# Two spiking layers of a transformer kernel: the normalisation inside the layer, first products two columns ahead of the second

## The chip, the core and the metric

The kernel runs on one core of one Trainium2 chip. PE multiplies (PEld loads its weights), DVE, ACT and POOL are the vector, scalar and GpSimd engines, SP issues the DMAs. The metric is the device time of one execution in microseconds (us); a median of several runs stands for a kernel.

## The reference, cut to what matters

The model has six parts in this order: mixture of experts, linear attention, mixture of experts, **spiking layer**, softmax attention, **spiking layer**. The stream x has 4096 tokens of 256 numbers. A spiking layer adds half of this to x, from the layer norm of x:

```python
h = jnp.square(jax.nn.relu(jnp.einsum('bsd,fd->bsf', x, W_fc)))     # 256 -> 1024
y = jnp.einsum('bsf,df->bsd', h, W_proj)                             # 1024 -> 256
def step(mem, _):
    reset = spike_fn(mem - THRESHOLD)                                # 1.0; spike_fn(u) = u > 0
    mem_new = BETA * mem + y - reset * THRESHOLD                     # 0.9
    return (mem_new, spike_fn(mem_new - THRESHOLD))
_, spks = jax.lax.scan(step, jnp.zeros_like(y), None, length=5)
return jnp.sum(spks, axis=0) / 5
```

Both layers use the same two weight matrices. All of it is float32.

## The kernel before, in words

x stays in SBUF as 32 tiles of 128 tokens. A product of float32 quality is made of three products of the type fp32r: each operand is split in a rounded first part and the rest (x1 and x2 of the normed tokens, h1 and h2 of the squares, first and second of a weight matrix), and first×first, first×second and second×first are added up.

A spiking layer is two stages, with a barrier of all engines between them.

`stage_norm` (L115) loads both matrices whole. POOL makes their first parts (L142) and rests (L144). Meanwhile DVE takes the statistics of all 32 tiles (`dve_stats`, L72 to L87, with one root on ACT, L94), and then the tiles go round a ring of four: DVE normalises (L99), PE turns the tile (L190), ACT writes x1 (L181), DVE writes the rest x2 (L166).

`stage_spikes` (L665) goes through eight groups `g` of four tiles, 512 tokens. The 1024 hidden features are eight columns `f` of 128, in two halves of four. For each half PE makes four **up** blocks (L713, six matmuls each into `hp`) and then four **down** blocks (L725, twelve matmuls each into `yp`, which gathers over all eight columns). ACT makes of each `hp` the relu `r` (L748), its square `h` (L751) and the rounded square `h1` (L753); POOL makes `h2` = h - h1 (L771), for which the down block waits (`h_split`). After the eighth column ACT copies `yp` to `y` (`copy_y`, L740). The down blocks of the next group wait for that copy (`y_ready`), and the copy waits until DVE has done with the y before it (`y_free`).

DVE runs the **neuron chain** of a group on tiles of 128x1024: `first` (L783, the first comparison), then four times `decay` (L786), `reset` (L790) and `count` (L795), then `add_to_x` (L800), 14 steps in all (`L = 14`, counted by the semaphore `neuron`), each waiting for the one before. DVE has no other work in this stage, and all engines run loops (`Fori`) over g. In the last layer SP stores four tiles behind each chain (L698).

Of the kernel before, what the change touches and what calls it, by code (L numbers as in the profile page):

```python
# [5 lines left out]
P = 128  # L6
# [106 lines left out]


def stage_norm(nc, core, stage, x1, x2, weights):  # L115

    T, x = core["T"], core["x"]  # L120
    RING = 4
    G = T // RING
    with ExitStack() as ctx:
        s = Scope(nc, ctx, stage)
        ln = stats_buffers(s, T)
        xn = s.sb("xn", [P, RING, D])
        tr = [s.ps(f"tr{k}", [P, DC, P]) for k in range(RING)]
        xn_ready, tr_done = s.sem("xn_ready"), s.sem("tr_done")
        x1_done, x2_done = s.sem("x1_done"), s.sem("x2_done")
        weights_in, part1_done = [s.sem(f"weights_in{n}") for n in range(len(weights))], s.sem("part1_done")  # L130
        block = ctx.enter_context(nc.Block())

        @block.sync
        def _(sp):
            for n, (dst, src, _, _) in enumerate(weights):
                sp.dma_start(dst[:, :], src).then_inc(weights_in[n], 16)

        @block.gpsimd
        def _(pool):
            for n, (raw, _, part1, part2) in enumerate(weights):  # L140
                pool.wait_ge(weights_in[n], 16)
                pool.tensor_copy(part1[:, :], raw[:, :]).then_inc(part1_done, 1)  # L142
                pool.wait_ge(part1_done, n + 1)
                pool.tensor_tensor(part2[:, :], raw[:, :], part1[:, :].bitcast(F32), ALU.subtract)  # L144

        def tiles(eng, step):

            for k in range(RING):
                step(0, k, "first")
            with eng.Fori(0, G - 2) as i:  # L150
                for k in range(RING):
                    step(i + 1, k, "inside")
            for k in range(RING):
                step(G - 1, k, "last")

        @block.vector
        def _(dve):
            dve_stats(dve, x, T, ln)
            for k in range(RING):
                dve_normalise(dve, xn[:, k, :], x, ln, k).then_inc(xn_ready, 1)  # L160

            def step(n, k, position):
                t = n * RING + k

# [21 lines left out]
        def _(pe):  # L186
# [6 lines left out]
            for k in range(RING):  # L193
                transposes(k, k)
# [1787 lines left out]
```

## Time and profile before

| | us |
|---|---|
| median of 3 runs (lowest to highest) | 3869.24 (3861.09 to 3877.82) |
| the profiled execution | 3871.11 |
| its span | 3869.3 |
| first spiking layer, from its first DMA to its last DVE step | 1477.1 to 1757.2 |
| second spiking layer, the same | 3584.1 to 3865.3 |

From the page:

```profile
PE 3330.0 (86%) x26777; PEld 2149.2 (56%) x26777; DVE 2438.8 (63%) x3404; ACT 1991.3 (51%) x3906; POOL 1031.0 (27%) x840
...
PE   5999729997899935886389999999999999999786
DVE  6343343334533335886288888888788888882688
POOL 2666541111466664660100000000000000000364
PEclk8999859997899966998669999999899999999799
...
L771 POOL TENSOR_TENSOR spikes_h<-spikes_h 128x512 fp32r<-128x512 f32 x128 | 267.0, 2112 | 218.5 <-ACT spikes_h L753 218.5
L725 PE MATMUL spikes_yp<-spike_first,spikes_h 128*128 128x256 f32 x1024 | 213.7, 294 | 47.9 <-POOL spikes_h L771 46.3
```

The first line gives each engine's busy time over the whole program. The next four cut the span in 40 slices of 96.7 us; a digit is the busy share in tenths, or the granted clock of PE. The spiking layers lie in slices 16 to 19 and 38 to 40 (counted from one), where DVE and POOL are busy together. The last two lines are groups of instructions: busy time in all, mean ns of one, and the engine's idle time before them with what ended it. In the rows further down, `L` with a number is a line of the kernel before.

### The profile page before, as it was taken

Reading aid. Unit: us, or ns where it says so; the run is one execution under the profiler, and the core shown is the slowest. Engines: PE = TensorE matmul, PEld = TensorE weight load, DVE = VectorE, ACT = ScalarE, POOL = GpSimd, SP = SyncE. Lnnn points to the kernel's source line nnn. Section 1 sums busy time; section 2 is a strip of 40 time slices with the busy share of each in tenths; the row PEclk is TensorE's granted clock in tenths of the full one; section 3 lists DMA queues with packets and bytes.
Section 4 is the critical chain, followed back from the end, with each engine's and each line's share of the span. In section 5 each row is a group of like instructions: output and inputs, shape, how many; then the busy total and the mean of one; then the engine's idle time right before and its main releaser. Section 6 shows DMA issues by size and latency. Waiting matters only on the chain. (4 is left out here: it accounts for less than half of the span.)

```text
span 3869.3 us, 73507 instructions
## 1 busy us (share of the span) xinstructions
PE 3330.0 (86%) x26777; PEld 2149.2 (56%) x26777; DVE 2438.8 (63%) x3404; ACT 1991.3 (51%) x3906; POOL 1031.0 (27%) x840
## 2 busy tenths in 40 slices
PE   5999729997899935886389999999999999999786
PEld 3899629996689933773233434343334343435575
DVE  6343343334533335886288888888788888882688
ACT  2455312222345513552037777777677777776453
POOL 2666541111466664660100000000000000000364
PEclk8999859997899966998669999999899999999799
DMA  5355420000145531003300010000010101000000
GB/s 196 123 173 174 129 74 1 0 0 12 54 149 174 175 102 45 0 0 118 100 14 22 14 22 14 22 15 22 11 26 10 27 10 27 2 2 4 22 22 22
DMA packets 121523, 206.02 MB, mean 53 GB/s; under 512 B 18832, under 2 KB 76048, under 8 KB 120720
## 3 DMA queue, kind: packets, MB, share of 16 engines
q1 hardware_dynamic: 108944, 168.56, 13.6%
q0 software_dynamic: 12288, 33.57, 2.7%
q8 instruction: 184, 3.01, 0.3%
q14 instruction: 107, 0.88, 0.1%
HBM read 127.61 MB, written 73.92 MB: 52 GB/s over the span
## 5 line engine op out<-in xcount | busy, mean ns | idle before, releaser
L1774 DVE TENSOR_REDUCE soft4h_top<-soft4h_ap 128x2 f32<-128x1024 f32 (+3 forms) x1152 | 1270.5, 1133 | 256.0 <-PE soft4h_ap L1586 167.0
L1732 ACT ACTIVATE soft4h_p<-soft4h_st 128x512 f32<-128x512 f32 (+3 forms) x2304 | 1172.9, 560 | 381.2 <-PE soft4h_st L1649 200.7
L1649 PE MATMUL soft4h_st<-soft4h_qs,soft4h_ks 50*128 50x512 f32 (+3 forms) x2304 | 788.5, 443 | 2.9 <-issue 2.9
L1586 PE MATMUL soft4h_ap<-soft4h_ks,soft4h_qs 48*128 48x512 f32 (+3 forms) x2304 | 724.2, 447 | 66.9 <-DMA soft4h_ks<-soft_qk_parts 42.1
L1681 PE MATMUL soft4h_op<-soft4h_p,soft4h_vh 128*17 128x256 f32 (+1 forms) x8704 | 712.6, 382 | 8.8 <-ACT soft4h_op_sb L1742 7.3
L1649 PEld LDWEIGHTS soft4h_st<-soft4h_qs,soft4h_ks 50*128 50x128 f32 x2304 | 341.7, 186 | 491.2 <-ACT soft4h_p L1732 361.9
L633 DVE TENSOR_TENSOR experts_h<-experts_h 128x512 fp32r<-128x512 f32 x248 | 212.4, 870 | 400.5 <-ACT experts_h L607 400.5
L1586 PEld LDWEIGHTS soft4h_ap<-soft4h_ks,soft4h_qs 48*128 48x128 f32 x2304 | 320.9, 190 | 125.6 <-DVE soft4h_top L1774 73.3
L554 PE MATMUL experts_yp<-moe_first,experts_h 128*128 128x256 f32 x1984 | 367.6, 283 | 0.0
L771 POOL TENSOR_TENSOR spikes_h<-spikes_h 128x512 fp32r<-128x512 f32 x128 | 267.0, 2112 | 218.5 <-ACT spikes_h L753 218.5
L1681 PEld LDWEIGHTS soft4h_op<-soft4h_p,soft4h_vh 128*17 128x17 f32 x8704 | 151.7, 95 | 293.8 <-ACT soft4h_p L1732 148.0
L554 PEld LDWEIGHTS experts_yp<-moe_first,experts_h 128*128 128x128 f32 x1984 | 310.1, 189 | 0.7
L554 PE MATMUL experts_yp<-moe_second,experts_h 128*128 128x256 f32 x992 | 278.5, 281 | 0.0
L725 PE MATMUL spikes_yp<-spike_first,spikes_h 128*128 128x256 f32 x1024 | 213.7, 294 | 47.9 <-POOL spikes_h L771 46.3
L1556 POOL TENSOR_TENSOR soft_o_all<-soft4h_og,soft4h_rden 128x128 f32<-128x128 f32 (+1 forms) x64 | 25.8, 404 | 830.6 <-DVE soft4h_og L1797 830.4
L606 ACT ACTIVATE experts_h<-experts_hp 128x512 f32<-128x512 f32 x248 | 148.5, 599 | 187.7 <-PE experts_hp L547 187.7
L1545 POOL TENSOR_TENSOR soft4h_neg_parts<-soft4h_neg,soft4h_zero 128x8 fp32r<-128x8 f32 x64 | 12.8, 200 | 757.6 <-DVE soft4h_neg L1778 757.6
L725 PEld LDWEIGHTS spikes_yp<-spike_first,spikes_h 128*128 128x128 f32 x1024 | 166.4, 190 | 77.0 <-POOL spikes_h L771 68.0
L547 PE MATMUL experts_hp<-experts_xb,moe_first 128*128 128x512 f32 x736 | 202.4, 396 | 4.3 <-DVE experts_xb L638 4.3
L554 PEld LDWEIGHTS experts_yp<-moe_second,experts_h 128*128 128x128 f32 x992 | 187.4, 189 | 0.7
L516 POOL DMA_INDIRECT slots_x<-moe_xn,moe_slot x128 | 128.0, 1000 | 147.6 <-POOLq L31 109.2
L547 PEld LDWEIGHTS experts_hp<-experts_xb,moe_first 128*128 128x128 f32 x736 | 135.1, 188 | 34.2 <-DVE experts_xb L638 4.7
(235 smaller groups left out, 4983.9 us busy)
## 6 DMA issues: line engine op xcount, KB each, us to landing
moe_raw<-in_up SPq DMA_DIRECT2D x48, 512.0 KB, 3.5
moe_raw<-in_dn SPq DMA_DIRECT2D x48, 512.0 KB, 3.6
experts_xr<-slots_x SPq DMA_DIRECT2D x46, 512.0 KB, 4.6
slots_y<-moe_xn SPq DMA_DIRECT2D x46, 512.0 KB
soft_qk_parts<-soft4p_parts SPq DMA_DIRECT2D x32, 512.0 KB, 2.7
soft4h_qs<-soft_qk_parts SPq DMA_DIRECT2D x384, 32.0 KB
slots_x<-route_blank SPq DMA_DIRECT2D x23, 512.0 KB, 13.8
soft4h_ks<-soft_qk_parts SPq DMA_DIRECT2D x128, 64.0 KB
```

What stands on the lines that cost most here:

```text
L516: pool.indirect_dma_start(slots_x[:, :], at, xn[:, t, :], None).then_inc(scattered, 16)
L547: mm = pe.matmul(hp[f][:, :], w[:, c * F + f * P:c * F + (f + 1) * P], v[c], start=(k == 0), stop=(k == 5))
L554: mm = pe.matmul(yp[t // 2][:, t % 2, :], a[:, f, t * P:(t + 1) * P], b[:, f * D:(f + 1) * D], start=(f == 0 and k == 0), stop=(f == FT - ...
L606: act.activation(h[:, f, :], hp[f][:, :], ACT.Silu)
L633: dve.tensor_tensor(h2[:, f, :], h[:, f, :], h1[:, f, :].bitcast(F32), ALU.subtract).then_inc(h_split, 1)
L725: mm = pe.matmul(yp[:, t, 0:D], a[:, f, t * P:(t + 1) * P], b[:, at:at + D], start=(half == 0 and f == 0 and k == 0), stop=(half == 1 and ...
L771: pool.tensor_tensor(h2[:, f % HT, :], h[:, f % HT, :], h1[:, f % HT, :].bitcast(F32), ALU.subtract).then_inc(h_split, 1)
L1586: return pe.matmul(ap[slot][:, h, 0:width], qs[k][b:b + KA, t * P:(t + 1) * P], ks[k][b:b + KA, c * N:c * N + width], start=True, stop=c ! ...
L1649: mm = pe.matmul(bank[h][:, lo:N], ks[k][b:b + KS, kt * P:(kt + 1) * P], qs[k][b:b + KS, g * N + lo:(g + 1) * N], start=True, stop=not dia ...
L1681: mm = pe.matmul(op[strip:strip + M, lo:HN], vh[k][:, kt, h, :], p[i % P_RING][:, h, qh * HN + lo:(qh + 1) * HN], start=(kt == 0), stop=(i ...
L1732: act.activation(p[i % P_RING][:, h, lo:N], st[(2 * i + h) % ST_RING][:, lo:N], ACT.Exp, scale=SCALE).then_inc(m["exp_done"], 1)
L1774: dve.reduce_max(top[g % 2][:, :, t % TG, c:c + 1], ap[slot][:, :, 0:width], AX_X).then_inc(m["a_free"], 1)
```

## The change

`stage_norm` is gone, and `stage_spikes` does its work too. The matrices are loaded and split in halves; the first parts are made by ACT (`cast`), the rests by POOL. Statistics are taken in three parts: tiles 0 to 3, 4 to 7, 8 to 31. PE makes the up block of a column two columns ahead of its down block, over the border of a group too; `hp` has three buffers for four, the fourth (`trp`) takes the turned tiles. While a group runs, the four tiles of the next are turned and written to x1 and x2, and those of the one after it normalised. ACT scales the count (`scale_count`) into the tile `leak`, for which the chain's last step, the addition to x, waits (`part_done`); the count goes to and fro between two buffers. The loops are written out.

```diff
-                        stage_norm(nc, core, f"norm{n}", x1, x2, weights)
@@ PE @@
+            def transposes(t):
+                pe.wait_ge(xn_ready, t + 1)
+                if t >= TT:
+                    pe.wait_ge(x2_done, t)
...
+            def up(g, f):
+                n = g * FT + f
+                if f == 0:
+                    pe.wait_ge(x2_done, (g + 1) * TT)
+                if g == 0 and f % HT == 0:
+                    pe.wait_ge(split_done, f // HT + 1)
+                if n >= UT:
+                    pe.wait_ge(act_done, n + 1 - UT)
...
+            def down(g, f):
+                n = g * FT + f
+                if g == 0 and f % HT == 0:
+                    pe.wait_ge(split_done, f // HT + 3)
+                if f == 0 and g:
+                    pe.wait_ge(y_ready, g)
+                pe.wait_ge(h_split, n + 1)
...
+            for g in range(G):
+                for f in range(FT):
+                    if f == 0:
+                        up(g, 2)
+                        up(g, 3)
+                    elif 2 <= f < FT - 2:
+                        up(g, f + 2)
+                        if g + 1 < G:
+                            transposes((g + 1) * TT + f - 2)
+                    elif f >= FT - 2 and g + 1 < G:
+                        up(g + 1, f - FT + 2)
+                    down(g, f)
@@ ACT @@
+            def cast(n):
+                act.wait_ge(weights_in[n], 16)
+                raw, _, first, _ = halves[n]
+                act.activation(first, raw, ACT.Copy).then_inc(cast_done, 1)
...
+            def copy_y(g):
+                act.wait_ge(h_used, (g + 1) * FT)
+                if g:
+                    act.wait_ge(y_free, g)
                 act.activation(y[:, :, :], yp[:, :, 0:D], ACT.Copy).then_inc(y_ready, 1)
+            def scale_count(g):
+                act.wait_ge(neuron, g * L + L - 1)
+                act.activation(leak[:, :, :], spk[(STEPS - 1) % 2][:, :, :], ACT.Copy, scale=0.5 / STEPS).then_inc(part_done, 1)
+            for part in range(2):
+                std_of(act, *PARTS[part], ln, part, core["cols"][:, 0:1])
+            cast(0)
+            for t in range(TT):
+                turned_out(t)
+            for n in range(1, 4):
+                cast(n)
+            squares(0, 0)
+            squares(0, 1)
+            for g in range(G):
+                for f in range(FT):
+                    if f == 0:
+                        if g:
+                            copy_y(g - 1)
+                        squares(g, 2)
+                        squares(g, 3)
+                        if g == 0:
+                            std_of(act, *PARTS[2], ln, 2, core["cols"][:, 0:1])
...
+                if g:
+                    scale_count(g - 1)
@@ POOL @@
+            for n, (raw, _, first, second) in enumerate(halves):
+                pool.wait_ge(cast_done, n + 1)
+                pool.tensor_tensor(second, raw, first.bitcast(F32), ALU.subtract).then_inc(split_done, 1)
@@ DVE @@
             def add_to_x(g):
-                return dve.scalar_tensor_tensor(out=xg, in0=spk[:, :, :], scalar=0.5 / STEPS, in1=xg,
-                                                op0=ALU.mult, op1=ALU.add)
+                dve.wait_ge(part_done, g + 1)
+                return dve.tensor_tensor(xg, xg, leak[:, :, :], ALU.add)
...
+            stats_of(dve, x, *PARTS[0], ln, 0)
+            for t in range(TT):
+                normalise(t)
+            stats_of(dve, x, *PARTS[1], ln, 1)
+            for t in range(TT):
+                rest(t)
+                normalise(TT + t)
+            stats_of(dve, x, *PARTS[2], ln, 2)
+            for g in range(G):
+                done = 0
+                for k in range(TT):
+                    if g:
+                        neuron_steps(g - 1, done, 3 + 2 * k)
+                        done = 3 + 2 * k
+                    if g + 1 < G:
+                        rest((g + 1) * TT + k)
+                        normalise((g + 2) * TT + k)
+                if g:
+                    neuron_steps(g - 1, done, L)
+            neuron_steps(G - 1, 0, L)
```

On PE, in the middle of a group, the kernel before had up blocks in a row and then down blocks in a row (`hp` and `yp` are the results, REGISTER_ALU counts the loop):

```order
L713 MATMUL spikes_hp<-spike_xT,spike_first 128x512 x4
L713 MATMUL spikes_hp<-spike_xT,spike_second 128x512 x2
L708 REGISTER_ALU
L713 MATMUL spikes_hp<-spike_xT,spike_first 128x512 x4
L713 MATMUL spikes_hp<-spike_xT,spike_second 128x512 x2
L718 REGISTER_ALU
L721 REGISTER_ALU
L725 MATMUL spikes_yp<-spike_first,spikes_h 128x256
```

Now, at columns 2 to 5 of a group, one up block and two transposes stand between two down blocks:

```order
L699 MATMUL spikes_yp<-spike_first,spikes_h 128x256
L686 MATMUL spikes_hp<-spike_xT,spike_first 128x512 x4
L686 MATMUL spikes_hp<-spike_xT,spike_second 128x512 x2
L671 MATMUL spikes_trp<-core_ident,spikes_xn 128x128 x2
L699 MATMUL spikes_yp<-spike_first,spikes_h 128x256
L699 MATMUL spikes_yp<-spike_second,spikes_h 128x256
```

What moved: a down block no longer follows the squares of its own half at once, and PE turns tiles (`trp`) inside a group.

On DVE the neuron chain stood alone, one step behind the other (ISA and REGISTER_ALU belong to loop and semaphores):

```order
L783 TENSOR_SCALAR spikes_spk<-spikes_y 128x1024
L811 ISA
L786 SCALAR_TENSOR_TENSOR spikes_leak<-spikes_y 128x1024
L811 REGISTER_ALU
L790 SCALAR_TENSOR_TENSOR spikes_mem<-spikes_y,spikes_leak 128x1024
L811 REGISTER_ALU
L795 SCALAR_TENSOR_TENSOR spikes_spk<-spikes_mem,spikes_spk 128x1024
```

Now, from the end of one group's chain into the next:

```order
L828 TENSOR_TENSOR core_x<-core_x,spikes_leak 128x1024
L810 TENSOR_SCALAR spikes_spk<-spikes_y 128x1024
L813 SCALAR_TENSOR_TENSOR spikes_leak<-spikes_y 128x1024
L817 SCALAR_TENSOR_TENSOR spikes_mem<-spikes_y,spikes_leak 128x1024
L801 TENSOR_TENSOR spike_xT<-spikes_trp,spike_xT 128x2x128
L99 TENSOR_SCALAR spikes_xn<-core_x,spikes_ln_mean,spikes_ln_rstd 128x256
L822 SCALAR_TENSOR_TENSOR spikes_spk<-spikes_mem,spikes_spk 128x1024
L813 SCALAR_TENSOR_TENSOR spikes_leak<-spikes_mem,spikes_y 128x1024
```

What moved: a rest (L801) and a normalisation (L99) stand behind three steps, and three more pairs each behind two further steps.

## Rows read from the trace of the kernel before

**Rows 1.** the windows of the first spiking layer: busy us (x instructions) by engine, granted clock.

```profile
1477.00:1518.00 41.00, 20.23 (x64) 9.64 (x64) 39.35 (x103) 13.90 (x34) 12.72 (x4) 0.50 0.14 51
...
1518.00:1758.00 240.00, 195.78 (x1152) 166.46 (x1152) 179.51 (x112) 114.86 (x200) 133.52 (x64) 0.96 0.00 0
```

**Rows 2.** the timeline of ACT: start us, us, engine, line, operation, tiles [idle before].

```profile
1543.68 1.03 ACT L740 ACTIVATE spikes_y<-spikes_yp 128x1024 f32<-128x1024 f32 x1 [3.24 <-PE spikes_yp L725]
...
1600.88 0.60 ACT L748 ACTIVATE spikes_r<-spikes_hp 128x512 f32<-128x512 f32 x1 [0.36 <-PE spikes_hp L713]
...
1602.05 0.62 ACT L753 ACTIVATE spikes_h<-spikes_r 128x512 fp32r<-128x512 f32 x1
...
1738.93 1.02 ACT L740 ACTIVATE spikes_y<-spikes_yp 128x1024 f32<-128x1024 f32 x1 [5.69 <-PE spikes_yp L725]
...
3651.78 1.03 ACT L740 ACTIVATE spikes_y<-spikes_yp 128x1024 f32<-128x1024 f32 x1 [3.24 <-PE spikes_yp L725]
```

**Rows 3.** the timeline at the two layers' starts, and a row of the DMA issues.

```profile
1477.08 0.35 SPq L136 DMA_DIRECT2D spike_raw<-in_fc  x1
...
1477.43 10.55 DVE L72 BATCH_NORM_STATS2 norm_ln_raw<-core_x  x32 [3.61 <-PEq L31]
...
1488.55 1.91 DVE L77 TENSOR_TENSOR norm_ln_tmp<-norm_ln_raw 128x32 f32<-128x32 f32 x1
...
1490.47 4.50 POOL L144 TENSOR_TENSOR spike_second<-spike_raw,spike_first 128x2048 fp32r<-128x2048 f32 x1
...
1490.62 4.38 DVE L80 TENSOR_SCALAR norm_ln_mean<-norm_ln_tmp 128x32 f32<-128x32 f32 x1
...
1496.10 1.38 DVE L99 TENSOR_SCALAR norm_xn<-core_x,norm_ln_mean,norm_ln_rstd 128x256 f32<-128x256 f32 x4
...
spike_raw<-in_proj SPq DMA_DIRECT2D x1, 1024.0 KB, 7.0
...
3584.05 0.35 SPq L136 DMA_DIRECT2D spike_raw<-in_fc  x1
```

**Rows 4.** the timeline of DVE, a middle group and the first layer's last.

```profile
1600.55 0.69 DVE L783 TENSOR_SCALAR spikes_spk<-spikes_y 128x1024 f32<-128x1024 f32 x1 [4.07 <-ACT spikes_y L740]
...
1603.80 2.20 DVE L795 SCALAR_TENSOR_TENSOR spikes_spk<-spikes_mem,spikes_spk 128x1024 f32<-128x1024 f32 x1
...
1740.72 1.22 DVE L786 SCALAR_TENSOR_TENSOR spikes_leak<-spikes_y 128x1024 f32<-128x1024 f32 x1
...
1755.96 1.23 DVE L800 SCALAR_TENSOR_TENSOR core_x<-spikes_spk,core_x 128x1024 f32 x1 [0.15 <-DVE spikes_spk L795]
```

**Rows 5.** POOL in the timeline; L771's durations by source line (min, median, max).

```profile
955.53 2.34 POOL L288 TENSOR_TENSOR moe_second<-moe_raw,moe_first 128x1024 fp32r<-128x1024 f32 x1
...
1602.82 8.76 POOL L771 TENSOR_TENSOR spikes_h<-spikes_h 128x512 fp32r<-128x512 f32 x4 [5.20 <-ACT spikes_h L753]
...
L771 POOL TENSOR_TENSOR spikes_h<-spikes_h x128: 1290/2257/2273, 1524.1 to 3843.0; 128x512 fp32r<-128x512 f32 x128
```

**Rows 6.** the timeline of PE, up products, a down block, two transposes.

```profile
1600.60 1.07 PE L713 MATMUL spikes_hp<-spike_xT,spike_first 128*128 x4
...
1601.96 1.07 PE L713 MATMUL spikes_hp<-spike_xT,spike_first 128*128 x4
...
1732.76 0.39 PE L725 MATMUL spikes_yp<-spike_first,spikes_h 128*128 128x256 f32 x1 [0.53 <-POOL spikes_h L771]
...
1734.18 0.28 PE L725 MATMUL spikes_yp<-spike_first,spikes_h 128*128 128x256 f32 x1
...
3561.48 0.38 PE L1846 MATMUL soft4o_trp<-core_ident,soft_o_all 128*128 128x128 f32 x2
```

**Rows 7.** the waits of 1518 to 1758 us: waiter, awaited, us in total, times, longest.

```profile
PE spikes_yp L725 <- POOL spikes_h L771: 23.1, 49, 0.5
```

**Rows 8.** the timeline of DVE and POOL in an expert stage.

```profile
1114.18 2.72 POOL L523 TENSOR_TENSOR moe_second<-moe_raw,moe_first 128x1024 fp32r<-128x1024 f32 x1
...
1114.57 1.27 DVE L638 TENSOR_TENSOR experts_xb<-experts_tr,experts_xb 128x512 fp32r<-128x512 f32 x2
```

More of the change, by code:

```diff
@@ L112, in load_x @@
                 sp.dma_start(core[name][:, :], const_dram[name]).then_inc(const_in, 16)
[L115 to L163, printed above, removed]
-                dve.wait_ge(x1_done, t + 1)
-                dve.tensor_tensor(x2[:, :, bass.ts(t, P)], tr[k][:, :, :],
-                                  x1[:, :, bass.ts(t, P)].bitcast(F32), ALU.subtract).then_inc(x2_done, 1)
-                if position != "last":
-                    dve_normalise(dve, xn[:, k, :], x, ln, t + RING).then_inc(xn_ready, 1)
-            tiles(dve, step)
-        @block.scalar
-        def _(act):
-            act_std(act, ln, core["cols"][:, 0:1])
-            def step(n, k, position):
-                t = n * RING + k
-                act.wait_ge(tr_done, t + 1)
-                act.activation(x1[:, :, bass.ts(t, P)], tr[k][:, :, :], ACT.Copy).then_inc(x1_done, 1)
-            tiles(act, step)
-        @block.tensor
-        def _(pe):
-            def transposes(t, k):
-                pe.wait_ge(xn_ready, t + 1)
-                for c in range(DC):
-                    mm = pe.transpose(tr[k][:, c, :], xn[:, k, c * P:(c + 1) * P], core["ident"][:, :])
-                mm.then_inc(tr_done, 1)
-            for k in range(RING):
-                transposes(k, k)
-            def step(n, k, position):
-                t = n * RING + k
-                pe.wait_ge(x2_done, t + 1)
-                if position != "last":
-                    transposes(t + RING, k)
-            tiles(pe, step)
@@ L690, in stage_spikes, with turned @@
         block = ctx.enter_context(nc.Block())
-        if out_dram is not None:
-            @block.sync
-            def _(sp):
+        halves = []
+        for (raw, src, first, second), c in ((fc, DC), (pj, 1)):
+            for half in range(2):
+                halves.append(tuple(w.rearrange("p (c n) -> p c n", c=c)[:, :, half * (DC * F // c // 2):(half + 1) * (DC * F // c // 2)]
+                                    for w in (raw[:, :], src, first[:, :], second[:, :])))
+        def turned(t):
+            return [trp, *hp][t][:, 0:DC * P] if t < TT else trp[:, 0:DC * P]
@@ new lines, in _ @@
+            for t in range(TT):
+                transposes(t)
+            up(0, 0)
+            up(0, 1)
+            for g in range(G):
[10 more added lines that the diff above has]
+                    down(g, f)
```

188 lines of the change are left out of this document (110 added, 78 removed).

## The prediction

> **What bounds the kernel now.** The page came first: 3869.3 us of span, and 3871.1 us for that same execution, 1.9 us above the median of 3869.2. Everything below is worked out against 3871.1. The change touches only the two spiking layers, so I looked at them alone, by windows. The first has a normalising stage of 41 us, in which PE is granted only its lower level (0.50), and then 240 us of products in which PE is busy 196, DVE 180, POOL 134 [rows 1]. No engine is full, so waits decide.
>
> Next came ACT's rows. `copy_y` marks the groups of four tiles: the first at 1543.68, the eighth at 1738.93, so seven periods of 27.9 us [rows 2]. From the layer's start (1477.08) to the first copy is 66.6 us, in the second layer 67.7 [rows 2, 3]. From the first copy to the last neuron step (1757.2) is 213.5 [rows 2, 4]. A layer is these two pieces.
>
> Then DVE. In the last group, with POOL done, the copy and the chain's first step take 1.79 us (1738.93 to 1740.72: 1.06 and 0.73), each further step 1.27 (twelve from 1740.72 to 1755.96), and the chain without the copy 17.2. In a middle group steps also take 2.20 [rows 4]. The same is seen on POOL: L771 takes 1.29 alone but 2.26 in the median, four in 8.76 [rows 5]. A DVE step and a POOL subtraction that meet pass one after the other: the pair costs 2.23, so each meeting costs DVE 0.97. In before, PE pays for it: a column's up products are 1.36, its down products 1.42+0.12=1.54 with the fill after a wait and 1.44 in a row (twelve at 0.12) [rows 6], but the down blocks come at POOL's pace of 2.2 and PE waits for L771 again and again, 23.1 us in 49 waits [rows 7], beside the fill of each half while PE has nothing to multiply.
>
> **The change part by part.** Four edits: no stage of its own for the norm; up products two columns ahead; x2 and normalisation woven into the neuron chain; the last scaling handed from DVE to ACT with a wait each way.
>
> *Start of a layer* (us after its first DMA). DVE starts at 0.35. Statistics of one tile cost 10.55/32=0.33 [rows 3], of four 1.3. The small steps behind them and the root on ACT took 8.1 us before (1488.0 to 1496.10), of which L80, beside POOL's L144, took 4.4 and L77 1.9; 1.8 is left, and POOL is idle there now. A normalisation is 1.38/4, some 0.33 at their pace [rows 3], a rest half of L638's 0.64 [rows 8]. So: 4 tiles 1.7, small steps 3.5, four normalised 4.8, next four and their root 7.9. ACT makes the first cast behind that second root, at 7.5; the weights are there (the slower of both loads landed 7.0 after issue [rows 3]). A cast of half a matrix has 1024 columns a partition, as `copy_y` has: 1.05 [rows 2]. Turned tiles, 0.42 each: 8.6 to 10.3; three casts to 13.5. DVE alternates rest and normalisation from 9.0; x2 of group 0 is there at 11.4. PE multiplies from 11.4: first column some 2.3 at the lower clock (twice 1.36 at most), three more at 1.36: 17.9. POOL has four splits at 2.34 [rows 5]: the first 8.6 to 11.0, then 11.4 to 18.3; only then its first L771, done at 19.6, which the first down block awaits. ACT is held meanwhile by the root of the last 24 tiles: DVE has their statistics at 11.7+7.9=19.6, and its small steps now meet up to three L771: 24.0. ACT's fifth column runs 24.0 to 25.7. From there PE goes on nearly without gaps: downs 0 and 1 to 22.5, up 4 to 23.9, and per column 1.36+1.44+0.25 (two transposes, between 0.2 and the 0.38 of [rows 6]); up of group 1 waits for x2 of group 1 at 35.6; its last down ends at 41.3. First copy: 41.3, against 66.6 and 67.7. Gain 25.3+26.4=51.7. This is the term that moves the time.
>
> *Steady group*, counted from its copy C. PE: down 0 from 1.1, down 1 to 4.0, up 4 to 5.4, transposes to 5.6. ACT is at column 4 until 7.2 (a column is 1.67 a piece, 1.8 with its end [rows 2]), then turns tile 0 by 7.6. DVE has its three steps behind it at about 5.3 and waits: the first rest starts at 7.6. From there, in order: four rests and normalisations 4×0.66=2.6; steps 3 to 12, ten at 1.26=12.6; ACT's scaling with both handovers 1.1; the addition 1.26; release 0.2. That is 25.4 with no meeting at all. PE's own work is 8×(1.36+1.44)+4×0.25=23.4, and its last down of the walk ends at 24.9. So the neuron chain ends last, and `copy_y` (with PE's next down blocks behind `y_ready`, ACT's next columns behind the copy) waits for `y_free`.
> Meetings: of eight L771 two fall before the first rest. Six are left. Laid out one by one against the steps, they cost 0.3, 0.5, 0.5, 1.0 (two meet the same pair), 0.2 and 0.2: 2.7, since a meeting that begins in mid-step costs DVE only the rest of POOL's turn. Bounds: none, 25.4; all six at 1.25, 32.9; six at the seen 0.97, 31.2. I take the laid-out 28.1, which lies next to the 27.9 of now: the woven-in work eats what the earlier up products give.
> The first period is 1.5 longer, since PE has not run ahead (29.6); five follow at 28.1, one of them 1.1 shorter, having no normalisation; the seventh has no rests: 19.5+6×0.97=25.3 (floor 19.5). The tail is now 17.2 plus the copy 1.05 plus the scaling 1.1=19.4. Sum 29.6+140.5-1.1+25.3+19.4=213.7, against 213.5. Nothing is won or lost here in my value.
>
> *Count in two buffers*: same instruction, no cost. *Addition* as tensor-tensor instead of with a scalar: same elements, nothing. *Output stores*: still behind the last step, as before. Four loads for two: same bytes, landed before they are used.
>
> Sum: 3871.1 - 51.7 + 2×0.2 = 3819.8; on the median's footing 3818. I state 3820.
>
> **A rule weighed.** The normalisation L99 is a tensor-scalar from one SBUF tile; in every one of its rows it meets no POOL work, so the trace doesn't show whether it must wait. Its pace, 256 columns in 0.33, is that of single rate; L783, 1024 columns in 0.69, runs at twice that [rows 3, 4]. L80, also a tensor-scalar, began at 1490.62, just behind POOL's L144 at 1490.47, and ended with it: 4.38 us for 32 columns [rows 3]. The rest L801 reads PSUM and one SBUF tile; L638, the same form, kept to 0.64 apiece while L523 ran on POOL [rows 8]. The sum has neither waiting.
> The Trainium skill (SBUF — State Buffer, "Who interferes with whom") says that VectorE and GpSimd share one pair of ports as an exclusive lock, taken by a vector instruction with two SBUF inputs or in a two-port mode, and that tensor_scalar can enter such a mode. By that rule the rest is free, and the normalisation may wait; the rows on the steps (2.20 for 1.27) agree with the lock. What a waiting L99 makes of the time is the second case below.
>
> **The rivals.**
> *The normalisation waits for POOL.* For: L80 did. Against: its single-rate pace. Three normalisations at the start then wait out splits 0 to 2; x2 of group 0 comes at 16.9, the last statistics at 26.6, the root and ACT's fifth column 5 later. In a steady group it costs about another 0.8. Two layers: 2×(5+6×0.8)=20: 3840.
> *PE sets the pace.* If meetings cost nearly nothing, the period is 25.4 to 26 and the seventh 20 to 23. Then 2×(6×2.5+3)=36 less: 3785. For: ACT's two handovers leave gaps in which L771 passes free. Against: steps of 2.20 in every group now.
> *The chain pays for each meeting in full (slower side).* A DVE step that comes just behind POOL's start waits its whole turn, 1.25 (L771 alone, less its own start). Six such meetings in each of six periods, 32.9: 6×4.8, and 1.7 in the seventh, against the 25.9 won: 3881. It decides from a period of 28.1+25.9/6=32.4. Against: in before six steps of 2.20 cost 0.97 each, not 1.25. At 31, seen cost on all six, two thirds of the gain at the start are lost (2×6×2.9=35): 3855, no change within 0.5%.
> *The change doesn't do what it says*: if PE started its products no earlier, the first copy would stay at 66; only the root of the last 24 tiles holding ACT could do that, and it would have to be 20 us late. I give it nothing.
>
> **How the numbers follow.** Faster or slower by 0.5% is 19 us, about what a measurement here can tell from no change. My sum 0.55 (3820, own range 3803 to 3838), waiting normalisation 0.17 (3840), PE's pace 0.13 (3785), about 31 us a period 0.09 (3855), full price 0.06 (3881). Faster by over 0.5% (under 3850): the first three and a little of the fourth, 0.86. Within: 0.09. Slower: 0.05. The range of 3788 to 3850 leaves out the full price, most of the 31-us case and half of PE's.
>
> **What would show it.** Right: the first `copy_y` 40 to 43 us after the layer's first DMA; periods of 27 to 29; in them DVE nearly full, and ACT's `copy_y` released by DVE's addition, not by PE; L801 at 0.33 to 0.42 even beside POOL; one wait of DVE for ACT's first turned tile per group, and PE idle once per group before the next group's first up block. Wrong: a first copy past 46, L99 rows over 0.5 us, periods under 26 or over 30, or `copy_y` released by PE's down products.

## The result and the profile after

| | us |
|---|---|
| before, median of 17 runs (lowest to highest) | 3867.07 (3857.68 to 3884.01) |
| after, median of 17 runs | 3851.10 (3839.48 to 3872.53) |
| ratio, 95% interval | 0.9958, 0.9943 to 0.9973 |
| the profiled execution of after, its span | 3848.99, 3847.2 |

The change made the kernel 16 us faster, 0.4%. The forecast was 3820, with a range of 3788 to 3850. The time lies 31 us above the forecast and 1 us outside the range, and its gain is inside the bound that the prediction called no change. The direction was right; two thirds of the gain were not there.

From the page of the kernel after: busy time, and the groups that answer to L771 and L725.

```profile
PE 3295.1 (86%) x26777; PEld 2145.2 (56%) x26777; DVE 2419.8 (63%) x3432; ACT 2017.6 (52%) x3934; POOL 958.8 (25%) x840
...
L793 POOL TENSOR_TENSOR spikes_h<-spikes_h 128x512 fp32r<-128x512 f32 x128 | 201.2, 1572 | 258.6 <-ACT spikes_h L743 210.5
L699 PE MATMUL spikes_yp<-spike_first,spikes_h 128*128 128x256 f32 x1024 | 216.7, 297 | 18.0 <-ACT spikes_y L749 15.8
```

What the change set out to do shows in the last two lines. PE no longer waits for POOL before its down blocks: 47.9 us of idle time, nearly all for POOL, have become 18.0, mostly for ACT's `copy_y`. POOL's subtraction fell from 2.11 to 1.57 us in the mean, so it meets fewer DVE steps.

The layers, by the starts of `copy_y` (L749) and of the layer's first DMA; the rows of before are [rows 2 to 4]:

| us | before | predicted | after, layer 1 | after, layer 2 |
|---|---|---|---|---|
| start to first copy | 66.6, 67.7 | 41.3 | 45.3 | 45.7 |
| first period | 27.9 | 29.6 | 30.4 | 31.9 |
| second to fifth | 27.9 | 28.1 | 30.8 each | 30.8 each |
| sixth, seventh | 27.9 | 27.0, 25.3 | 29.9, 25.4 | 28.3, 25.4 |
| last copy to the end | 18.3 | 19.4 | 19.3 | 19.3 |
| whole layer | 280.1, 281.2 | 255.0 | 273.6 | 273.9 |

Both layers together went from 561.3 to 547.5: 13.8 us less. The other 8 us between the two profiled executions lie in stages that are the same code; the medians differ by 16. The start won 21.3 and 22.0, and the rest of the layer gave back 14.8 and 14.7. Against the forecast each layer is on average 18.8 us too long: 4.2 at the start, 14.7 in the periods, and the tail is 0.1 shorter. So two steps failed.

**The start.** The timeline of DVE, POOL and PE in the first layer of after, and L99's rows by source line (min, median, max in ns).

```profile
1480.46 1.86 DVE L99 TENSOR_SCALAR spikes_xn<-core_x,spikes_ln_mean,spikes_ln_rstd 128x256 f32<-128x256 f32 x1
...
1482.58 2.10 DVE L99 TENSOR_SCALAR spikes_xn<-core_x,spikes_ln_mean,spikes_ln_rstd 128x256 f32<-128x256 f32 x1
...
1489.32 7.93 DVE L583 BATCH_NORM_STATS2 spikes_ln_raw<-core_x 128x6 f32<-128x256 f32 x24
...
1479.83 9.43 POOL L788 TENSOR_TENSOR spike_second<-spike_raw,spike_first 128x1024 fp32r<-128x1024 f32 x4 [13.84 <-ACT spike_first L725]
...
1487.42 2.08 PE L686 MATMUL spikes_hp<-spike_xT,spike_first 128*128 128x512 f32 x4 [10.02 <-DVE spike_xT L801]
...
L99 DVE TENSOR_SCALAR spikes_xn<-core_x,spikes_ln_mean,spikes_ln_rstd x64: 396/861/2122, 1475.0 to 3759.3; 128x256 f32<-128x256 f32 x64
```

Each of the four normalisations beside POOL's splits takes 1.9 to 2.1 us where 0.33 had been counted. The statistics of the last 24 tiles start 17.2 us after the layer's start; by the prediction they should have ended at 19.6. PE waits for the fourth rest, L801, which stands behind three of these normalisations on DVE: its first up block starts at 15.3 instead of 11.4. From there to the first copy 30.0 us pass, and 29.9 had been summed, though in other parts (the down blocks begin at 22.3, not 19.6). So the late start of PE makes the loss here.

**A middle group**, with its copy C at 1578.61. First the timeline of ACT, then that of DVE, then that of PE.

```profile
1578.61 1.02 ACT L749 ACTIVATE spikes_y<-spikes_yp 128x1024 f32<-128x1024 f32 x1 [1.65 <-DVEq L845]
...
1601.46 0.60 ACT L736 ACTIVATE spikes_r<-spikes_hp 128x512 f32<-128x512 f32 x1 [5.54 <-PE spikes_hp L686]
...
1605.06 0.60 ACT L736 ACTIVATE spikes_r<-spikes_hp 128x512 f32<-128x512 f32 x1 [1.82 <-PE spikes_hp L686]
...
1606.75 1.04 ACT L753 ACTIVATE spikes_leak<-spikes_spk 128x1024 f32<-128x1024 f32 x1
1609.44 1.02 ACT L749 ACTIVATE spikes_y<-spikes_yp 128x1024 f32<-128x1024 f32 x1 [1.65 <-DVEq L845]
```

```profile
1586.34 0.42 DVE L801 TENSOR_TENSOR spike_xT<-spikes_trp,spike_xT 128x256 fp32r<-128x256 f32 x1 [2.48 <-ACT spike_xT L729]
1586.68 0.88 DVE L99 TENSOR_SCALAR spikes_xn<-core_x,spikes_ln_mean,spikes_ln_rstd 128x256 f32<-128x256 f32 x1
...
1590.20 1.04 DVE L99 TENSOR_SCALAR spikes_xn<-core_x,spikes_ln_mean,spikes_ln_rstd 128x256 f32<-128x256 f32 x1
...
1592.41 2.20 DVE L822 SCALAR_TENSOR_TENSOR spikes_spk<-spikes_mem,spikes_spk 128x1024 f32<-128x1024 f32 x1
...
1596.43 2.18 DVE L817 SCALAR_TENSOR_TENSOR spikes_mem<-spikes_mem,spikes_leak 128x1024 f32<-128x1024 f32 x1
1598.54 0.41 DVE L801 TENSOR_TENSOR spike_xT<-spikes_trp,spike_xT 128x256 fp32r<-128x256 f32 x1
...
1602.96 1.23 DVE L822 SCALAR_TENSOR_TENSOR spikes_spk<-spikes_mem,spikes_spk 128x1024 f32<-128x1024 f32 x1
1607.89 1.40 DVE L828 TENSOR_TENSOR core_x<-core_x,spikes_leak 128x1024 f32<-128x1024 f32 x1 [3.71 <-ACT spikes_leak L753]
```

```profile
1599.00 1.56 PE L686 MATMUL spikes_hp<-spike_xT,spike_first 128*128 128x512 f32 x4 [2.09 <-DVE spike_xT L801]
1603.47 1.10 PE L686 MATMUL spikes_hp<-spike_xT,spike_first 128*128 128x512 f32 x4
```

DVE's first rest starts at C+7.7 (predicted 7.6). Its last count ends at 1604.19, C+25.6 (predicted 25.5). Up to here the sum of the prediction holds to 0.1. But ACT's scaling starts only at 1606.75, 2.56 us after the count it waits for. It names no releaser: ACT was not idle, it was at the second column of the next group. ACT takes its instructions in the order of the code, and in that order both columns stand ahead of the scaling. The other groups bear this out: in all eight periods of 30.8 the scaling starts at C+28.1. In six of them the count ends at C+25.6, in the second and third period of the second layer only at C+26.6 and C+26.7, and the period stays the same. They came late because PE's first up block of the next group waits for DVE's fourth rest (1598.54): PE stands idle for 2.09 us, and the 4.4 us behind that are slow, as these windows of PE's rows show (columns as in [rows 1]):

```profile
1599.00:1603.40 4.40, 4.40 (x18) 3.92 (x19) 4.30 (x5) 1.75 (x3) 0.09 (x1) 0.61 0.00 2
1603.40:1607.60 4.20, 4.20 (x26) 3.72 (x26) 0.78 (x1) 2.51 (x4) 2.62 (x2) 1.00 0.00 0
```

Granted 0.61, mostly the lower level, 1.2 GHz: the up and down blocks take 2.22 and 2.25 us there where 1.39 and 1.43 follow at 1.00. Idling and the slow blocks together put the columns 3.7 us back.

The Trainium skill (PSUM — Partial Sum Buffer, "Engine vs sequencer instructions") says that the queues of ScalarE, VectorE and GpSimd are strict FIFO; the row at 1606.75 agrees.

### The profile page after: what moved, and what is told of

Its sections match the earlier page's. It is cut to its first block and busy times, and to the rows that moved or that the text cites. A ratio compares the mean times of both kernels' runs of the same rounds, so it can differ in the third digit from the quotient of the medians.

```text
span 3847.2 us, 72116 instructions
## 1 busy us (share of the span) xinstructions
PE 3295.1 (86%) x26777; PEld 2145.2 (56%) x26777; DVE 2419.8 (63%) x3432; ACT 2017.6 (52%) x3934; POOL 958.8 (25%) x840
## 5 line engine op out<-in xcount | busy, mean ns | idle before, releaser
L793 POOL TENSOR_TENSOR spikes_h<-spikes_h 128x512 fp32r<-128x512 f32 x128 | 201.2, 1572 | 258.6 <-ACT spikes_h L743 210.5
L699 PE MATMUL spikes_yp<-spike_first,spikes_h 128*128 128x256 f32 x1024 | 216.7, 297 | 18.0 <-ACT spikes_y L749 15.8
L699 PEld LDWEIGHTS spikes_yp<-spike_first,spikes_h 128*128 128x128 f32 x1024 | 175.0, 200 | 25.7 <-ACT spikes_y L749 20.9
L686 PE MATMUL spikes_hp<-spike_xT,spike_first 128*128 128x512 f32 x512 | 146.2, 408 | 48.0 <-DVE spike_xT L801 48.0
L736 ACT ACTIVATE spikes_r<-spikes_hp 128x512 f32<-128x512 f32 x128 | 76.2, 595 | 175.5 <-PE spikes_hp L686 175.2
## 6 DMA issues: line engine op xcount, KB each, us to landing
slots_x<-route_blank SPq DMA_DIRECT2D x23, 512.0 KB, 14.8
```

The source lines that it names most:

```text
L686: mm = pe.matmul(hp[n % UT][:, :], w[:, at:at + P], v[:, c, g * N:(g + 1) * N], start=(k == 0), stop=(k == 5))
L699: mm = pe.matmul(yp[:, t, 0:D], a[:, f % HT, t * P:(t + 1) * P], b[:, f * D:(f + 1) * D], start=(f == 0 and k == 0), stop=(f == FT - 1 and ...
L793: pool.tensor_tensor(h2[:, n % HT, :], h[:, n % HT, :], h1[:, n % HT, :].bitcast(F32), ALU.subtract).then_inc(h_split, 1)
```

## The experiments

All are edits of the kernel after, unless said; ratios are to the kernel before, whose median was 3872.9, 3870.7 and 3877.1 in the three sets. "Periods" are those of the first layer.

### Does the normalisation wait for POOL? (m1_ports)

The model is left out: DVE runs the disputed forms on constant data, four rounds alone, then four beside a row of POOL subtractions of 128x512.

```diff
+                    step(dve.tensor_scalar(o2[:, 0:256], a[:, 0:256], mn[:, 0:1], rs[:, 0:1], ALU.subtract, ALU.mult))
...
+                    step(dve.tensor_scalar(o4[:, 0:1024], a[:, 0:1024], mn[:, 0:1], rs[:, 0:1], ALU.subtract, ALU.mult))
...
+                    step(dve.tensor_tensor(o6[:, 0:256], ps[:, 0:256], b[:, 0:256], ALU.subtract))
```

> Leaves out the whole model: DVE runs seven short operations four times, first with POOL idle, then beside POOL subtractions of 128x512 back to back, each operation waiting for the one before. Theory (the normalisation takes the port pair that POOL uses): tensor-scalar of 256 columns with two pointer scalars takes about 0.40 alone and up to 1.6 beside POOL, mean over 0.8; the same with constants as scalars likewise; the rest's form (PSUM and one SBUF tile) and the statistics keep 0.41 and 0.41 in both. Rival (L99 waited in the changed kernel for something else): pointer form keeps 0.40 beside POOL while the constant form waits.

The timeline of DVE, a round alone and one beside POOL (`m_ptr` has its scalars in tiles, as L99; `m_psum` is the form of the rest).

```profile
11.17 0.41 DVE L1976 TENSOR_SCALAR m_ptr<-m_a,m_mn,m_rs 128x256 f32<-128x256 f32 x1
...
11.95 0.81 DVE L1978 TENSOR_SCALAR m_ptr<-m_a,m_mn,m_rs 128x1024 f32<-128x1024 f32 x1
...
13.53 0.42 DVE L1980 TENSOR_TENSOR m_psum<-m_ps,m_b 128x256 f32<-128x256 f32 x1
...
33.34 0.78 DVE L1976 TENSOR_SCALAR m_ptr<-m_a,m_mn,m_rs 128x256 f32<-128x256 f32 x1
...
35.49 1.70 DVE L1978 TENSOR_SCALAR m_ptr<-m_a,m_mn,m_rs 128x1024 f32<-128x1024 f32 x1
...
38.90 0.42 DVE L1980 TENSOR_TENSOR m_psum<-m_ps,m_b 128x256 f32<-128x256 f32 x1
```

The normalisation's form waits (0.41 to 0.78, in the first round beside POOL 1.01; 0.81 to 1.70), the rest's does not (0.42 both times), nor do the statistics (0.43). And the pace was misread: 768 more columns cost 0.40 us, 0.52 ns each, with 0.28 us that each of these instructions pays. So 256 columns in 0.33 are a short row at the fast pace and not a row at a slower one.

### The start with no wait of the normalisation (e3_splits_after_norm)

```diff
                 pool.wait_ge(cast_done, n + 1)
+                pool.wait_ge(xn_ready, 2 * TT)
```

> The changed kernel with POOL's four weight splits held until the eighth tile is normalised. Theory (normalisations 5 to 8 waited out the splits): these four L99 take 0.40 instead of 1.9 to 2.1, x2 of group 0 is there at 11.5 instead of 15.2 us after the layer's start, and the root of the last 24 tiles comes 5 earlier; the splits end near 21.5 instead of 17.2, so the first copy_y moves little (44 to 47 against 45.3). Rival (the L99 rows are long for another reason): they stay near 2.

One run, 3863.51; the layers are the measure here. In the timeline DVE's normalisation is back at its own length, POOL's splits start 10.9 us after the layer's start instead of 7.7, and PE's first up block waits for POOL:

```profile
1492.37 0.41 DVE L99 TENSOR_SCALAR spikes_xn<-core_x,spikes_ln_mean,spikes_ln_rstd 128x256 f32<-128x256 f32 x1
...
1494.24 9.36 POOL L789 TENSOR_TENSOR spike_second<-spike_raw,spike_first 128x1024 fp32r<-128x1024 f32 x4 [17.00 <-DVE spikes_xn L99]
...
1496.73 2.05 PE L686 MATMUL spikes_hp<-spike_xT,spike_first 128*128 128x512 f32 x4 [8.08 <-POOL spike_second L789]
```

The root of the last 24 tiles now runs 24.4 us after the start (predicted 24.0; 27.3 in after), and group 0's x2 is there at 10.4 instead of 15.2. I had expected the root 5 us earlier and it is 2.9, since its small steps now meet POOL's subtractions of h2. But the first copy comes at 44.1 in both layers, only 1.2 and 1.7 earlier: PE's first up block now waits for the first split and starts at 13.4. The start is a choice between two waits, and 41.3 needed both to be absent.

### The scaling back on DVE (e1_add_on_dve)

```diff
-                dve.wait_ge(part_done, g + 1)
-                return dve.tensor_tensor(xg, xg, leak[:, :, :], ALU.add)
+                return dve.scalar_tensor_tensor(out=xg, in0=spk[(STEPS - 1) % 2][:, :, :], scalar=0.5 / STEPS, in1=xg,
+                                                op0=ALU.mult, op1=ALU.add)
```

> The changed kernel with the chain's last step on DVE as in before (no scaling on ACT, no wait for it). Theory (ACT's scaling stands behind the next group's columns 0 and 1 in ACT's order, 2.6 us after the last count is ready, and costs 1.04 itself): the addition starts right behind the last count, meets one POOL subtraction, and copy_y comes about 2.0 us earlier in each of seven periods (30.8 to 28.8), the tail 1.1 shorter: 15 us a layer, 30 in all, near 3820. Rival (copy_y is held by PE or by ACT's columns anyway): periods stay over 30.3, under 8 us in all.

3822.55 (3817.51 to 3835.66), ratio 0.9893 (0.9868 to 0.9918). Periods 29.2 29.1 28.1 29.1 28.0 26.8 24.2; the two layers take 516.8, 30.7 less than after. By the layers this one edit of the change cost over twice what the whole change won (13.8): undone, the rest of the change gains 1.1%.

### The same scaling, 1.7 us earlier in ACT's order (e9_scale_between_columns)

```diff
                     elif f >= FT - 2 and g + 1 < G:
                         squares(g + 1, f - FT + 2)
-                if g:
-                    scale_count(g - 1)
+                    if f == FT - 2 and g:
+                        scale_count(g - 1)
```

> ACT scales the count between the next group's first and second column instead of behind both; nothing else moves. Theory (the steady period is 30.8 and not 28.1 because the scaling stands behind columns that come late): the scaling starts right behind the last count, up to 2.56 us earlier, the second column ends some 1.1 later and just fits ahead of the copy; middle periods 28.3 to 28.8, twelve of them 2.2 shorter, so 26 us less than the changed kernel: about 3825. Rival (another wait stands just behind, as when the rests were moved): periods 30 to 30.8, time within 8 us of 3851.

3835.81 (3829.1 to 3845.1), ratio 0.9893 (0.9851 to 0.9935). The profiled execution has periods of 30.3 28.2 30.2 28.2 30.2 27.2 25.5, a mean of 29.2 for the second to fifth; the layers take 529.4, 18.1 less. The timeline of ACT in a group:

```profile
1585.63 1.06 ACT L753 ACTIVATE spikes_leak<-spikes_spk 128x1024 f32<-128x1024 f32 x1 [1.07 <-DVE spikes_spk L822]
1586.60 0.58 ACT L736 ACTIVATE spikes_r<-spikes_hp 128x512 f32<-128x512 f32 x1
...
1588.27 1.01 ACT L749 ACTIVATE spikes_y<-spikes_yp 128x1024 f32<-128x1024 f32 x1
```

The scaling now waits for DVE's last count and for nothing else, and the copy follows without a gap. Same work, same waits, one place in a queue: this isolates the step that failed. Periods of 28.2 are about what the theory said, but each second one of this layer is 2 us longer, so by the layers it carries 18 of the 26 us it claimed. (In the second layer three of the four middle periods are 29.2 to 29.3.) The timeline of DVE in a long one, with its copy at 1646.67:

```profile
1655.40 0.42 DVE L801 TENSOR_TENSOR spike_xT<-spikes_trp,spike_xT 128x256 fp32r<-128x256 f32 x1 [3.21 <-ACT spike_xT L729]
...
1672.01 2.19 DVE L822 SCALAR_TENSOR_TENSOR spikes_spk<-spikes_mem,spikes_spk 128x1024 f32<-128x1024 f32 x1
```

The copy came while PE was still at its up blocks; its down blocks begin at C+2.2 and not at C+1.1, the first rest at C+8.7 and not at C+7.7, and the last count now meets POOL (2.19). So behind the queue stands PE's own pace, one us away.

### The release (e2_no_release_step)

```diff
-                    act.wait_ge(y_free, g)
+                    act.wait_ge(neuron, g * L)
...
-                if hi == L:
-                    dve.wait_ge(neuron, g * L + L)
-                    dve.sem_inc(y_free, 1)
```

> The changed kernel, but copy_y waits for the chain's own count of steps, and DVE no longer waits for its last step to then raise y_free. Theory (the release costs the 1.0 us between the addition's end and the copy): periods fall by 0.8 to 1.0, 7 of them a layer, 11 to 14 us in all. Rival (the release is what a semaphore between engines costs anyway, some 0.15 to 0.2 saved): 2 to 3 us in all.

3853.82, ratio 0.9965 (0.9946 to 0.9985), middle periods 30.7 and 30.8: nothing. Of the 1.65 us that ACT idles ahead of `copy_y` I had put 1.0 down to the release. It is the addition: L828 runs 1607.89 to 1609.29, and the copy starts 0.15 later, just as the prediction had it (0.2). An idle time in brackets ends at its releaser, but it begins when its own engine ran dry.

### The rests earlier (e4_rests_earlier)

If PE's late up block is the root, DVE should give it the fourth rest earlier: behind step 8 instead of 9, the first behind step 4.

```diff
-                        neuron_steps(g - 1, done, 3 + 2 * k)
-                        done = 3 + 2 * k
+                        neuron_steps(g - 1, done, (4, 5, 7, 8)[k])
+                        done = (4, 5, 7, 8)[k]
```

> The changed kernel with the four rests and normalisations behind 4, 5, 7 and 8 steps of the neuron chain instead of 3, 5, 7 and 9. Theory (the next group's first up block waits for the fourth rest, then ACT's scaling waits behind that group's columns): DVE's idle 2.5 us before the first rest takes in one step, the fourth rest starts near 18 instead of 20 us after the copy, and the period falls by about 2, from 30.8 to 28.8: 25 us in all, near 3826. Rival (the count itself is what the scaling waits for, so only the filled step counts): 1.2 a period, 15 in all. Rival (no link to PE's start): nothing.

3864.18, ratio 0.9971 (0.9947 to 0.9996), periods 29.9 30.3 31.1 30.3 31.1 30.8 25.3: a miss; 28.8 had been expected. ACT's columns did come early, and the scaling then waited for DVE, in a group whose copy is at 1589.18:

```profile
1617.70 1.06 ACT L753 ACTIVATE spikes_leak<-spikes_spk 128x1024 f32<-128x1024 f32 x1 [2.63 <-DVE spikes_spk L822]
```

The last count ends at C+28.5 there, 2.9 later than in after. The cause lies at the group's start. PE, early now, stood idle for 3.89 us until the copy (1.33 in after), and what followed it was granted the lower level, as a window of this kernel shows:

```profile
1590.20:1595.50 5.30, 5.25 (x24) 5.25 (x25) 5.17 (x4) 3.28 (x7) 3.25 (x2) 0.50 0.00 0
```

The first two down blocks take 5.3 us instead of 2.97 (1579.69 to 1582.66 in after), and the first rest begins at C+10.0 instead of C+7.7. So the edit took one wait away and made DVE's chain, which had been 2.56 us early, the late one by as much. Here a PE that was early and then waited lost in speed what it had won.

### Meetings taken away, with and without the handover (e10, e11)

```diff
-                pool.tensor_tensor(h2[:, n % HT, :], h[:, n % HT, :], h1[:, n % HT, :].bitcast(F32),
+                w = N if n < HT else 32
+                pool.tensor_tensor(h2[:, n % HT, 0:w], h[:, n % HT, 0:w], h1[:, n % HT, 0:w].bitcast(F32),
```

> From the fifth column on POOL subtracts 32 of the 512 columns, so the product of h2 is partly an old one (left out: the rests of the squares); it takes the meetings of POOL and DVE away and leaves every other instruction. The prediction's floor for the period without meetings is 25.4. Theory (the scaling in ACT's queue is a wait of its own, set by PE's fourth rest): the rests come earlier too, rest 3 at C+17.5, ACT's two columns end at C+24.8, the scaling follows, period 27.3 to 28; time 3851 - 2x(7x3)= about 3808. Rival (meetings are the whole difference): period 25.4 to 26, time about 3780.

3787.83, ratio 0.9777 (0.9736 to 0.9817); periods 27.2, then 26.1 five times, then 19.4. The timeline of DVE and ACT in the group with its copy at 1566.15:

```profile
1573.88 0.42 DVE L802 TENSOR_TENSOR spike_xT<-spikes_trp,spike_xT 128x256 fp32r<-128x256 f32 x1 [3.46 <-ACT spike_xT L729]
1574.22 0.40 DVE L99 TENSOR_SCALAR spikes_xn<-core_x,spikes_ln_mean,spikes_ln_rstd 128x256 f32<-128x256 f32 x1
...
1587.45 1.22 DVE L823 SCALAR_TENSOR_TENSOR spikes_spk<-spikes_mem,spikes_spk 128x1024 f32<-128x1024 f32 x1
...
1589.70 1.04 ACT L753 ACTIVATE spikes_leak<-spikes_spk 128x1024 f32<-128x1024 f32 x1
```

The first rest is again at C+7.7; the last count ends at C+22.5, 3.05 earlier than in after. That is just what the long rows of after add up to: two normalisations at 0.88 and 1.04 for 0.40 (1.1) and two steps at 2.20 and 2.18 for 1.22 (1.9). The scaling stands only 1.0 behind the count instead of 2.56. The fourth rest is 3.0 earlier (C+16.9), but so is the count. What differs is the stretch behind it: from PE's up block after that rest to the scaling 6.2 us pass here and 7.7 in after, where PE idled 2.09 instead of 0.97 and two blocks ran at the lower clock, 1.65 us slower. So the 4.7 us that the meetings cost a period are 3.05 in the chain, 1.5 by way of ACT's queue, and 0.17 in the addition (1.40 for 1.23). That is a miss for the theory (27.3 to 28, 3808), and the rival that the meetings are the whole difference (25.4 to 26, 3780) came nearer. What is left of the queue without meetings is 1.0 us; the other 1.5 is the time of the slow blocks, passed on by the queue. (The short subtraction also brings h2 to PE sooner, but the page of after leaves at most 2.2 us of idle time for that at L699 in all, 18.0 less ACT's 15.8.)

> The run before with the scaling undone as well: DVE adds the scaled count itself, as in the kernel before. Both theories: no meeting and no handover, DVE's 14 steps and four rests and normalisations need 23.5, PE's own work 24 to 25: period 24.3 to 25.3. The four corners (with and without meetings, with and without the handover: 30.8, 28.7, this pair) show whether the two costs add up: if the handover costs 2.1 with meetings and again 2 or more without, its price is its queue and not the meetings; if under 1.3, the late columns came from the meetings.

3773.52, ratio 0.974 (0.9702 to 0.9778), periods 24.7. The four corners, a middle period:

| us | full subtraction | short subtraction |
|---|---|---|
| scaling on ACT | 30.8 (after) | 26.1 (e10) |
| scaling on DVE | 28.6, mean of the second to fifth (e1) | 24.7 (e11) |

The handover costs 2.2 us with the meetings and 1.4 without. That lies between the two marks I had set, so part of its price is its own and part came from the late columns. In e11 the copy starts 0.3 us behind ACT's last column: DVE and the products are then equally late, and no more is to be had from either alone.

### Towards a better version (e6, e7, e8, e12)

`e6` is e1 with the copy let go earlier: the chain last reads `y` in its eleventh step (the last decay), so the copy waits for that count and not for the addition.

```diff
-                    act.wait_ge(y_free, g)
+                    act.wait_ge(neuron, (g - 1) * L + 11)
```

> As e1 (addition on DVE), and copy_y waits only for the last step that reads y, the fourth decay, in place of the whole chain. Theory (with the addition on DVE the copy alternates between waiting for DVE and standing behind ACT's columns, periods 29.1 and 28.1): only ACT's order is left, periods of 28.0 or a little less, some 6 us in all below e1, near 3816. Rival (DVE's throughput sets the period): nothing against e1.

3828.19 (3826.85 to 3835.84), ratio 0.9897 (0.9874 to 0.992): the same as e1 in time, where 6 us less had been expected. The layers take 511.2 against 516.8; periods 29.2 27.7 27.7 29.2 27.7 28.3 21.2, but the last chain starts behind what was left of the one before it, which takes back most of the seventh period.

`e7` adds both e3's later splits and e4's places of the rests, `e8` (the second line) places them earlier still, `e12` puts them back to 3, 5, 7, 9.

```diff
+                        neuron_steps(g - 1, done, (4, 5, 7, 8)[k])
...
+                        neuron_steps(g - 1, done, (4, 5, 6, 7)[k])
```

> Four edits together: addition on DVE, copy_y after the last decay, rests behind 4, 5, 7 and 8 steps, splits held until the eighth tile is normalised. Theory: no wait of DVE or ACT on each other's end is left in a group; DVE's own work is 19.8 us with rests and normalisations, and 6 to 7 meetings with POOL and waits of the normalisations make it 26 to 27; periods near 26.5, first copy near 44, so 2 x 6 x 2.2 below e1: 3795. Rival (PE's next group still waits for the fourth rest and sets 28): 3812.

> As e7 with the rests behind 4, 5, 6 and 7 steps. Theory (the fourth rest is the gate of the next group, and comes one step earlier still): PE's idle before the first up block is gone, same DVE work, so between 0 and 10 us less than e7. Rival: rests now wait for ACT's turned tiles, which idles DVE, up to 5 us more than e7.

> The best kernel so far (3815) with the rests put back where the change has them, behind steps 3, 5, 7 and 9. If the earlier rests are what made it shorter (498.4 us for both layers), the layers come to 505 to 508 and the time to 3822 to 3825; if the early copy and the late splits alone carry it, 497 to 500 and 3815.

| | median | ratio (95%) | layers | periods |
|---|---|---|---|---|
| e7 | 3815.07 | 0.9866 (0.9843 to 0.9889) | 498.4 | 24.6 28.5 26.9 28.4 26.9 26.9 23.0 |
| e12 | 3820.12 | 0.9857 (0.981 to 0.9904) | 510.2 | 27.7 29.2 27.7 27.7 27.7 29.5 21.2 |
| e8 | 3842.76 | 0.9936 (0.9914 to 0.9959) | 530.8 | 25.2 29.7 29.7 30.8 30.8 30.5 24.0 |

e7 missed its 3795 by 20 us and came near the rival's 3812; e8, of which up to 10 us less or 5 more than e7 had been expected, took 28 more. By the layers e7 is 12 us shorter than e12; by their ratios to before, taken in different sets, they can't be told apart. So the rests' places, which won nothing in e4, shorten the layers once the handover and the late copy are gone, and one step further they cost 32 us. I had looked for 505 to 508 from e12; it is a little above. In e8 DVE comes to a rest before ACT has the tile, in the waits of 1560 to 1690 us:

```profile
DVE spike_xT L795 <- ACT spike_xT L729: 19.5, 8, 4.7
...
PE spikes_trp L671 <- DVE spike_xT L795: 13.2, 4, 3.3
```

DVE waits for ACT's turned tile, and PE for DVE's rest before it may turn the next: both engines wait in one loop. `e7` is faster than the kernel before (1.3%) and than after (0.9% by the ratios).

## Why the prediction was wrong

- **Start of a layer: wrong by 4.0 and 4.4 us.** The step that failed is "Its pace, 256 columns in 0.33, is that of single rate", and from it "The sum has neither waiting". L99 does wait (m1_ports; 2.1 us in after). The prediction had the counter-evidence, L80's 4.38 us, and the rival "The normalisation waits for POOL" with 5 us at the start, and it was the rival that came. Its terms were right in kind: x2 of group 0 came at 15.2 (16.9 by the rival, 11.4 by the sum), and PE's first up block with it, which is the 4 us. Its last statistics came at 25.1 (26.6), the root at 27.3, 3.3 later than in the sum, but the first copy did not wait for the root.
- **The rule on the shared ports** (the Trainium skill, SBUF — State Buffer, "Who interferes with whom") was laid beside the trace and not followed for L99. The runs bear it out in each part that was disputed: the rest free at 0.42, the normalisation not. I gave a pace read off one width more weight than a row that had shown the wait.
- **The chain's length in a steady group: right in its total, in part by luck.** First rest at C+7.7 (7.6), last count at C+25.6 (25.5). Without meetings the count ends at C+22.5 (e10) where the terms add up to 22.8. The meetings cost 3.05 (2.7 laid out), of which 1.1 are L99's, which the sum had at nothing, and 1.9 the chain's own. These errors cancelled.
- **Scaling: the other step that failed, 2.56 us in six of the eight periods of 30.8 (1.5 and 1.4 in the two with a later count).** "ACT's scaling with both handovers 1.1" holds in the tail (1743.32, 0.03 behind the count; 1.2 from there to the addition) and for e9, but not where ACT has the next group's columns ahead of it. The prediction did expect PE to idle ahead of `up(g+1, 0)`, and let PE's "last down of the walk" end at 24.9; it ended at C+27.8. It did not work out when ACT's two columns of the next group, which stand ahead of the scaling, would then end. `up(g+1, 0)` needs the fourth rest, at C+19.9; 2.1 us of idle PE and 4.4 us at a lower clock followed. With 0.17 for the addition beside POOL, 28.1 becomes 30.8. Without meetings the clock stayed at 1.00 and the scaling came 1.0 behind the count (e10, period 26.1 where the prediction had 25.4): so 1.0 of the 2.56 is the queue alone, and 1.5 the slow blocks that it passed on.
- **Release 0.2, tail 19.4, seventh period 25.3:** measured 0.15, 19.3, 25.4, and the seventh without meetings 19.4 (floor 19.5). Right.
- **Rivals.** "PE sets the pace" and "full price" didn't happen. The 31-us case had nearly the right period (30.8) from the wrong cause: it needed six meetings at 0.97, and there were two in full and two by L99, with the rest in a queue. With both misses in, 2×18.8=38 us of the 51 forecast were lost.
- **What would show it wrong:** two of its signs came, L99 rows over 0.5 us and periods over 30. The first copy stayed under its mark of 46, and `copy_y` was released by DVE's addition as expected.
- **The range** ended at 3850, one us short. Its only case with both a late start and longer periods, the waiting normalisation, added 0.8 us to a period and not 2.7, so it ended at 3840.

## What to carry to other kernels

When a small step is handed from a busy engine to an idle one, look up what stands ahead of it in the new engine's queue and when *that* can run; "the engine has time" is a mean, and the queue is in order. Follow the row of each engine to the first instruction of the next group before adding up a period. And a pace taken from one width says nothing of a rate: take two widths, or the slope, before a mode is ruled out by it.

## What the runs showed of the hardware that I had not expected

- A tensor-scalar with both scalars in tiles takes 0.41 us for 256 columns and 0.81 for 1024, with constants 0.29 and 0.69: the same 0.52 ns a column, and 0.12 us more with the scalars in tiles.
- Beside POOL's 128x512 subtractions a constant-scalar form of 256 columns takes 1.30 us, over four times its own 0.29, where 1024 columns of two SBUF tiles go from 1.22 to 1.71. The wait added lies between 0.37 us (256 columns, scalars in tiles, in three rounds of four) and 1.01 us and does not grow with the row, so a short row can be stretched the most. The order of the operations was not varied.
- PE's granted clock behind an idle time does not follow from the length of that idle time. Two windows of after, each from the start of the next group's first up block, in the first group (copy at 1517.39, 2.08 us idle before) and in the second (1547.79, 2.09 us idle):

```profile
1538.80:1542.80 4.00, 3.90 (x23) 3.47 (x24) 3.93 (x5) 1.75 (x3) 0.35 (x1) 1.00 0.01 4
1568.10:1572.10 4.00, 3.93 (x15) 3.46 (x16) 3.92 (x5) 1.53 (x3) 0.00 (x0) 0.60 0.00 0
```

  In both groups PE had also idled 1.4 us some 4 us earlier, but only in the second 1.32 us at the copy. In e9 the same 2.1 us are followed by 1.00 in five of the six groups in which PE had not waited for the copy, and by 0.57 to 0.63 in all four in which it had. Further places: 0.97 us, 1.00 (e10); 1.33 us, 1.00 (after); 3.89 us, 0.50 for 5.3 us (e4). What decides it stays open here; it made two of the costs.
